# Joining the layernorm halves on VectorE in the last phase of a fused attention and feed-forward block, with 40 unused matmuls in place of 28

## The edit

In the last phase the statistics of the y, x1 and f norms are joined by VectorE (`norm_moments`: one `bn_aggr` for each of the four tiles, then minus the mean and the variance plus epsilon for all four) right behind its own statistics. GpSimd waits for these and takes only the power. The other phases and the first norm keep GpSimd's way, now called `join_halves`. The unused matmuls behind the projection y go from 28 to 40.

```diff
--- before.py
+++ after.py
@@ -176,6 +176,7 @@
         neg_max = sb("neg_max", [HG * T, MAX_PARTS, P], BF16)
         den = sb("den", [P, T, HG])
         stats = [sb(f"stats{i}", [P, T, 6]) for i in range(4)]
+        last_moments = [sb(f"last_moments{i}", [P, T, 2]) for i in range(4)]
         spread = [sb(f"spread{i}", [P, 3, T]) for i in range(4)]
         rstd = [sb(f"rstd{i}", [P, T]) for i in range(4)]
         neg_mean = [sb(f"neg_mean{i}", [P, T]) for i in range(4)]
@@ -228,6 +229,7 @@
         root_ready = [sem(f"root_ready_{n}") for n in ("x", "y", "x1", "f")]
         normed = [sem(f"normed_{n}") for n in ("x", "y", "x1", "f")]
         tanh_ready, product_ready, silu_ready = sem("tanh_ready"), sem("product_ready"), sem("silu_ready")
+        moments_step = [sem(f"moments_step_{n}") for n in ("x", "y", "x1", "f")]
         spread_step = [sem(f"spread_step_{n}") for n in ("x", "y", "x1", "f")]
         sums_ready = [sem(f"sums_ready_{n}") for n in ("x", "y", "x1", "f")]
         x1_ready = sem("x1_ready")
@@ -578,7 +580,7 @@
                         warm(WARM[kind])
                     if ends(p) and kind == "y":
                         pe.wait_ge(o_copied, NG * p)
-                        keep_busy(28, o_acc[:])
+                        keep_busy(40, o_acc[:])
                 if p == -1 and n == 8:
                     turn_weights()
                 if n + 1 < SLOTS:
@@ -720,6 +722,17 @@
                     if t % 2:
                         ins.then_inc(normed[which], 1)
 
+            def norm_moments(which):
+
+                st, step = stats[which], moments_step[which]
+                dve.wait_ge(sums_ready[which], B)
+                for t in range(T):
+                    ins = nc.vector.bn_aggr(last_moments[which][:, t, :], st[:, t, :])
+                ins.then_inc(step, 1)
+                dve.wait_ge(step, 1)
+                nc.vector.tensor_scalar(neg_mean[which][:], last_moments[which][:, :, 0], -1.0, None, ALU.mult)
+                nc.vector.tensor_scalar(rstd[which][:], last_moments[which][:, :, 1], EPS, None, ALU.add).then_inc(step, 1)
+
             def fix(n):
 
                 kt = n % GS // 2
@@ -784,6 +797,8 @@
                 elif kind == "down":
                     dve.wait_ge(job_read, number)
                     norm_sums(yn, 3, (i,))
+                    if ends(p) and i == T - 1:
+                        norm_moments(3)
 
             def events(at):
 
@@ -795,9 +810,13 @@
                 if post and at == Y_SUMS:
                     dve.wait_ge(job_read, job_number(p, "y"))
                     norm_sums(yn, 1)
+                    if ends(p):
+                        norm_moments(1)
                 if post and at == X1_SUMS:
                     dve.wait_ge(x1_ready, p)
                     norm_sums(x1, 2)
+                    if ends(p):
+                        norm_moments(2)
 
             if p == -1:
                 dve.wait_ge(w_loaded, 16 * 4)
@@ -852,7 +871,7 @@
             pre, load, att, post = runs(p)
             j = p + 2
 
-            def inverse_root(which, b):
+            def join_halves(which, b):
 
                 st, step, done = stats[which], spread_step[which], 7 * b
                 total, gap, squares = (spread[which][:, i, :] for i in range(3))
@@ -871,6 +890,13 @@
                 pool.wait_ge(step, done + 6)
                 nc.gpsimd.tensor_tensor(rstd[which][:], gap, squares, ALU.add).then_inc(step, 1)
                 pool.wait_ge(step, done + 7)
+
+            def inverse_root(which, b):
+
+                if b == B - 1 and which:
+                    pool.wait_ge(moments_step[which], 2)
+                else:
+                    join_halves(which, b)
                 nc.gpsimd.tensor_tensor(rstd[which][:], rstd[which][:], minus_half[:], ALU.pow).then_inc(root_ready[which], 1)
                 wait(pool, root_ready[which], b + 1)
```

## The program it belongs to

```python
def attn(x):                        # 16 heads of 8, latent of 32
    q, k, v = x @ W_q, x @ W_k, x @ W_v
    latent_kv = (k + v) @ W_down_kv
    k_rec, v_rec = latent_kv @ W_up_k, latent_kv @ W_up_v      # split into heads
    scores = q k_rec^T / sqrt(128) * exp(-0.01 * |t_i - t_j|)
    return (softmax(scores) @ v_rec) @ W_o

def ffn(x):                         # hidden 384, weights are int / 127
    return (silu(x @ wg.T) * (x @ wu.T)) @ wd.T

x = x + layernorm(attn(layernorm(x)))
x = x + layernorm(ffn(layernorm(x)))     # eps 1e-5, no weights
```

## The kernel as it stood

| what | value |
| --- | --- |
| median time of 3 runs (lowest to highest) | 622.34 us (622.12 to 623.22) |
| the profiled execution's own time | 626.28 us |
| its span, first to last instruction | 624.5 us |
| mean granted TensorE clock in it | 0.944 of full speed |
| busy: PE, DVE, ACT, POOL | 541.4, 502.7, 351.6, 334.6 us |
| last phase, from the last heads' copy to the end | 587.59 to 624.5 us of the span |

### One profiled run, no edit

The page is one execution under the profiler, slowest core; times in us unless marked ns, Lnnn a source line. Parts: engine busy times, 40 slices in busy tenths (PEclk is TensorE's granted clock), DMA queues, the critical chain, the costliest instruction groups (busy, mean ns, idle before and its releaser), DMA issues.

```text
span 624.5 us, 11756 instructions
## 1 busy us (share of the span) xinstructions
PE 541.4 (87%) x4087; PEld 210.2 (34%) x4088; DVE 502.7 (80%) x1594; ACT 351.6 (56%) x440; POOL 334.6 (54%) x550
## 2 busy tenths in 40 slices
PE   4388997999998999899999999899989898889764
PEld 2122332233333433433243334333433334323322
DVE  2659899779898989898999889898989898974223
ACT  2410566456666675666666675666566655667501
POOL 6164228026964689466936695569743523334442
PEclk9765899679999999999999999999999999999988
DMA  3664873416163344434253606252533400100000
GB/s 89 213 118 93 264 154 119 130 28 139 31 204 86 90 83 143 130 86 103 71 174 88 130 14 210 69 123 49 193 80 82 91 1 3 36 2 20 9 9 17
DMA packets 54268, 58.94 MB, mean 94 GB/s; under 512 B 6593, under 2 KB 41473, under 8 KB 54209
## 3 DMA queue, kind: packets, MB, share of 16 engines
q1 hardware_dynamic: 53648, 56.36, 35.4%
q0 software_dynamic: 560, 1.84, 1.0%
HBM read 30.26 MB, written 27.26 MB: 92 GB/s over the span
## 4 chain that ended last, share of the span: by engine, by line
PE 53%; DVE 29%; POOL 6%; issue 3%; ACT 3%; POOLq 0%; DVEq 0%
DVE max_junk L739 18%; PE o_acc L479 15%; PE rowscore L468 11%; PE work L547 6%; PE work L510 4%; PE work L551 4%; PE score L454 3%; DVE stats L710 3%; DVE score L728 3%; PE score L434 2%; POOL x_res L880 2%; PE work L526 2%; POOL rstd L874 2%; DVE neg_max L761 1%; PE score L439 1%
## 5 line engine op out<-in xcount | busy, mean ns | idle before, releaser
L739 DVE CUSTOM_DVE_ANT_0 max_junk<-rowscore,fix_row 128x512 bf16<-128x512 f32 x512 | 333.5, 682 | 49.2 <-PE rowscore L468 44.6
L628 ACT ACTIVATE probs<-score 128x1024 f32<-128x1024 f32 x256 | 261.8, 1023 | 168.4 <-PE score L454 167.8
L468 PE MATMUL rowscore<-k_op,q_op 48*128 48x512 bf16 x512 | 152.7, 406 | 30.9 <-DVE row_max L739 29.1
L479 PE MATMUL o_acc<-probs,v_op 128*32 128x512 f32 x1024 | 140.1, 620 | 1.1 <-ACT probs L628 1.1
L860 POOL TENSOR_TENSOR spread<-stats 128x4 f32<-128x4 f32 x32 | 6.5, 202 | 214.2 <-DVE stats L710 214.2
L728 DVE TENSOR_TENSOR score<-score,fix_key 128x256 f32<-128x256 f32 x256 | 108.8, 425 | 11.9 <-PE score L443 11.8
L468 PEld LDWEIGHTS rowscore<-k_op,q_op 48*128 48x128 bf16 x512 | 37.3, 93 | 186.7 <-DVE row_max L739 144.2
L454 PE MATMUL score<-q_op,shift_rows 50*128 50x128 bf16 x512 | 59.4, 227 | 0.0
L443 PE MATMUL score<-q_op,k_op 48*128 48x128 bf16 x512 | 58.4, 221 | 0.0
L434 PE MATMUL score<-q_op,k_op 50*128 50x256 bf16 (+2 forms) x384 | 54.5, 277 | 0.4 <-ACT probs L628 0.3
L439 PE MATMUL score<-q_op,k_op 50*128 50x256 bf16 (+2 forms) x384 | 53.4, 274 | 0.0
(11 more groups left out here) (126 smaller groups left out, 626.5 us busy)
## 6 DMA issues: line engine op xcount, KB each, us to landing
qk_rows<-parts SPq DMA_DIRECT2D x32, 384.0 KB, 3.3
q_op<-qk_rows SPq DMA_DIRECT2D x64, 192.0 KB, 3.8
k_op<-qk_rows SPq DMA_DIRECT2D x64, 192.0 KB, 4.8
qk_rows<-parts SPq DMA_DIRECT2D x32, 256.0 KB, 3.6
qk_rows<-parts SPq DMA_DIRECT2D x32, 128.0 KB, 3.0
x_in<-L_attn_x SPq DMA_DIRECT2D x8, 256.0 KB, 2.8
q_op<-neg_max SPq DMA_DIRECT2D x128, 4.0 KB
x_res<-L_attn_x SPq DMA_DIRECT2D x8, 256.0 KB, 4.9
```

What stands on the lines that cost most here:

```text
L468: pe.matmul(rowscore[:, e, :], q_op[batch][rows, FORM_A, h, P * qt:P * qt + P], k_op[batch][rows, KEY_A, h, :], start=True, stop=True).the ...
L479: mm = pe.matmul(o_acc[32 * i:32 * i + 32, :], v[:, kt, g * HG + i, :], probs[:, (n + i // 2) % 4, i % 2, :], start=kt == 0, stop=kt == T - 1)
L628: nc.scalar.activation(probs[:, n % 4], score[:, n % 2], ACT.Exp, scale=SCORE_SCALE).then_inc(exp_done, 1)
L739: nc.vector.tensor_tensor_reduce(out=max_junk[:, e, :], in0=rowscore[:, e, :], in1=fix_row[:, first:first + S], scale=1.0, scalar=-3.0e38, ...
```

## A guess before measuring

The prediction took one serial chain to bound the kernel where the change acts. Savings of 3.4 us (norms), 0.4 us (transposes) and 2.4 us (feed-forward) sum to 6.2 us, giving 616.1 us, range 615.0 to 617.6 us.

## On the chip

The edit saved 0.78% of the run time.

The changed kernel takes 617.62 us (median of 7 runs, 617.11 to 624.10) beside 623.22 us for the kernel before in the same rounds (7 runs, 621.57 to 629.93). The ratio is 0.9922, with a 95% interval of 0.9894 to 0.9951: faster by 0.5 to 1.1%.

A forecast was written before the change was run, and what follows sets the result against it.

The forecast's parts named there:

- the sum: Last phase: 3.4 us from three norms, 0.4 us from transposes and 2.4 us from the feed-forward, 6.2 us saved in all.
- The norms: Joining of y, x1 and f statistics: VectorE's hand-over in 0.75 us for GpSimd's 1.89 us, saving 1.13 us each, 3.4 us.
- The clock: TensorE behind the unused matmuls: gap of 0.4 us, clock stays full, saving 0.4 us in transposes and 2.4 us in feed-forward.
- The level and the range: Whole kernel's time: 616.1 us, range 615.0 to 617.6 us, with a chance of 0.96 of being faster by over 0.2%.

## Looking back

### Why the sum was right and the range was not

**The main cause of the outcome.** The kernel got faster by 6.1 us in its last phase, and no gain elsewhere is shown: from the last heads' copy to the last residual it took 34.42 us before and 28.33 us after, 28.33 us again in a second execution. Some 3.3 us of it come from the three norms, 0.46 us from transposes and 2.25 us from feed-forward products that now run at full TensorE clock. With the aggregates alone and 28 matmuls the stretch took 30.01 us, with the 40 matmuls alone 31.73 us.

**The norms: right.** The prediction gave VectorE 0.75 us from the end of the statistics to the start of GpSimd's power, against 1.89 us for GpSimd's eight operations, and so 1.13 us for each norm (1.89 less 0.75 is 1.14). Measured: 0.79 us, so 1.10 us each. The four aggregates took 0.38 us together, 0.15 us each and largely overlapped; the two operations on 128x4 elements 0.17 and 0.16 us, also overlapped; the last 0.10 us is the hand-over to GpSimd. The prediction's 0.08 to 0.1 us for an operation on a few elements is right as the spacing of two that don't wait for each other (0.08 us) and not as the length of one. How its 0.75 us were put together it didn't say, so that they came within 0.04 us bears out the size and no method.

**The clock: right.** Before, TensorE idled for 5.21 us behind the unused matmuls, and the clock was at half from 602.9 to 609.7 us. The prediction said that the twelve extra matmuls, with the transposes 2.3 us nearer, leave TensorE a gap of 0.4 us, and that the clock then stays full. The gap was 0.37 us, the granted clock 1.00 from the unused matmuls to the end of the products; the transposes took 0.63 us (1.09 before, 0.46 us saved where 0.4 were forecast), and from the first gate product to the first down product it was 6.31 us (8.56 before, 2.25 us saved where 2.4 were forecast). The Trainium skill, "TensorE: Matmul & The Clock Gate", section "Back-to-back issue gap", gives about 216 ns as the gap of a single matmul of 512 columns at full clock, and about 131 ns for one in a sustained stream of weight loads and matmuls. The trace agrees with the first and not with the second, though the unused matmuls have a weight load each: 27 of them in 5.99 us before and 39 in 8.58 us after, 0.216 us for each one more.

**The aggregates alone would have left part of it.** A question that the prediction did not put is whether 28 matmuls would have been enough once the norms are shorter. They are not: with 28 the clock fell to half 4.6 us behind the last of them, though TensorE had taken up work 1.7 us before, and the gate and up products lost 1.7 us. Nor are the norms needed to hold the clock: with the 40 matmuls and the old norms it stayed at 1.00 over an idle time of 2.62 us. So the two halves of the change overlap: alone they save 4.41 and 2.69 us, 7.10 us in sum, together 6.09 us, since the shorter norms cut the slow stretch that the matmuls remove.

**The level and the range: wrong.** The prediction was 616.1 us. The step that failed is the last: the saving of 6.2 us was taken off 622.34 us, the median of three runs that lay within 1.1 us of each other, as though the rest of the kernel were fixed, and the range was only 615.0 to 617.6 us. The time was 617.62 us, 1.5 us above the prediction and 0.02 us above the range, so on which side of that bound it fell was luck. The starting level was too low by 0.88 us: beside the changed kernel the kernel before had a median of 623.22 us. The drop between the two medians was 5.60 us in place of 6.2 us: 0.1 us of the difference is in the last phase (6.09 us), 0.2 us is time outside the span (2.0 us in place of 1.8 us), and the last 0.3 us are within the noise of the two medians, since the interval of their ratio is some 3.6 us wide. What was missing is the spread of the early part. The kernel before ran from 621.25 to 628.17 us in 21 runs on one chip, closely along its mean granted clock (correlation -0.97): near 628 us at 0.942, 621.4 us at 0.961. The changed kernel did likewise: 624.10 us at 0.944 and 617.11 us at 0.962, while its second set of runs had a median of 617.00 us, inside the range. Two executions of the changed kernel with the same last phase, 28.33 us, reached it at 591.26 and at 586.24 us; in the first the clock was at 0.66 from 120 to 130 us, in the second at 1.00. A range that holds a median had to take in what this early clock does to it, by my estimate from these runs some 2 us either way. The profile before hinted at it: its own execution took 626.28 us, 3.9 us above the median, with the clock at 0.50 from 120 to 130 us, long ahead of the change.

**What stays open.** Why the clock falls a second time, between 100 and 130 us, in some executions and not in others was not tried. That the early clock sets the time, and is not slow together with it for a third reason, is read from the correlation and from five traces; no run held the clock. The 0.2 us more outside the span have no cause shown. For the aggregates with 28 matmuls, the trace doesn't tell whether the 0.3 us more of idle time (2.94 against 2.62 us) or the shorter run of matmuls ahead of it made the clock fall, since the kernel with the 40 matmuls differs in both. The length of the idle time alone doesn't decide it: in the kernel with the 40 matmuls alone, the clock held over those 2.62 us and fell 2.3 us behind the last product down.

### What to carry to other kernels

Where a serial tail has tiny operations, count them: eight on GpSimd with semaphores cost 1.9 us, six on VectorE, which overlapped, 0.8 us. When an idle stretch of TensorE is shortened and padded at once, price the two together, since they save part of the same slow stretch, and look at the clock behind the gap and not only in it. Before giving a range, compare the profiled execution's own time with the median: if they differ by more than the range is wide (3.9 us against 2.6 us here), find where, and let the range hold it; compare two kernels by the stretch that the change touches when the rest drifts.

### What the runs showed of the hardware

- The granted clock fell 4.6 to 4.7 us behind the last unused matmul in two kernels, whether TensorE was still idle just before (transposes from 603.36 us, fall at 602.9 us) or had done 0.63 us of transposes and begun a product (fall at 600.7 us). Taking up work in time did not prevent it there; with the longer run of matmuls and 2.62 us of idle time it did not fall. The delay is no constant: behind the last product down, with nothing for TensorE to follow, the fall came after 2.3 us with the 40 matmuls alone (617.07 to 619.4 us) and after 3.3 us in the kernel before (616.62 to 620.0 us, from a mean of 0.66 between 619 and 622 us).
- A fall in the middle of work was given back after 3.4 us of steady products (600.7 to 604.1 us), and cost 1.7 us.
- The same kernel takes from 621.3 to 628.2 us on one chip closely along its mean clock. In five profiles the last phase starts the later the more the clock lacked from 20 to 140 us: at 585.49 and 586.24 us for 24.0 us lacking, 587.59 us for 29.1 us, 590.74 and 591.26 us for 34.0 and 34.2 us. The three late ones have a second dip at 100 to 130 us and the other two don't.
- On VectorE one aggregate (128x2 from 128x6) took 0.15 us and four in a row 0.38 us, and operations on 128x4 elements 0.17 us; two that didn't wait for each other began 0.08 us apart. On GpSimd an operation on 128x4 elements took 0.19 to 0.24 us and the power 1.03 us.
